# Row mix of a criss-cross attention: two row tiles of 64 keys, then four of 32, with weights dealt out by GpSimd

### What is the reference?

```python
q = x @ Wq + bq; k = x @ Wk + bk; v = x @ Wv + bv        # x: (8, 96, 96, 512); q, k have 64 channels
sv = einsum('bhwc,bgwc->bhwg', q, k)                     # scores along a column, the diagonal masked
sh = einsum('bhwc,bhuc->bhwu', q, k)                     # scores along a row
a = softmax(concatenate([sv, sh], -1))
av, ah = a[..., :96], a[..., 96:]
y = einsum('bhwg,bgwc->bhwc', av, v) + einsum('bhwu,bhuc->bhwc', ah, v)
out = y * gamma + x                                      # float32
```

### What was edited?

The three parts of a row's keys become keys 0, 1 and 2 modulo 3. Parts 0 and 2 of a row lie on 64 adjacent partitions and are multiplied together: rows 0 and 1 side by side on two tiles of 64 rows, then rows 2 and 3. Part 1 of all four rows then goes on four tiles of 32 rows. A mix is thus 8 + 8 + 16 = 32 matmuls in place of 48. To lay the weights out so, GpSimd's one multiplication in place becomes two into a buffer `p_rows` of its own, and the exponentials are kept in plain order. Each row of `xr` is loaded with two DMAs in place of one. In GpSimd's program the sum of operands of a pair now comes before the scaling of the pair's second group.

```diff
-    e_rows = [a.tensor(f"e_rows{i}", [W, PARTS, R, STRIP]) for i in range(GR)]
+    e_rows = [a.tensor(f"e_rows{i}", [W, R, L]) for i in range(GR)]
...
+    p_rows = c.tensor("p_rows", [W, PARTS, P])
...
+    UPPER, LOWER, REST = range(PARTS)
+    X_PART = {UPPER: 0, REST: 1, LOWER: 2}
...
-            sp.dma_start(xr[g % 2][r * STRIP:(r + 1) * STRIP, :, :], x[n].rearrange("(p i) c -> p i c", i=PARTS)).then_inc(
-                xr_loaded[g % 2], 16)
+            keys = x[n].rearrange("(j t) c -> j t c", t=PARTS)
+            even, odd = (slice((r % 2) * 2 * STRIP + at, (r % 2) * 2 * STRIP + at + STRIP) for at in (0, STRIP))
+            if r < 2:
+                sp.dma_start(xr[g % 2][even, 0:2, :], keys[:, 0:2, :]).then_inc(xr_loaded[g % 2], 16)
+                sp.dma_start(xr[g % 2][odd, 0, :], keys[:, 2, :]).then_inc(xr_loaded[g % 2], 16)
+            else:
+                sp.dma_start(xr[g % 2][even, 2, :], keys[:, 0, :]).then_inc(xr_loaded[g % 2], 16)
+                sp.dma_start(xr[g % 2][odd, 1:3, :], keys[:, 1:3, :]).then_inc(xr_loaded[g % 2], 16)
...
             if g >= 2:
-                sp.wait_ge(p_rows_turned, g - 1)
+                sp.wait_ge(p_rows_made, 2 * (g - 1))
...
-            nc.gpsimd.tensor_tensor(e_in[g % 2][:, :, :, :], e_in[g % 2][:, :, :, :],
-                                    factor_t[:, g * R:(g + 1) * R].unsqueeze(1).unsqueeze(3).to_broadcast([W, PARTS, R, STRIP]),
+            else:
+                pool.wait_ge(p_rows_turned, g)
+            exps = e_in[g % 2][:, :, :].rearrange("w r (j t) -> w r t j", t=PARTS)
+            scale = factor_t[:, g * R:(g + 1) * R]
+            nc.gpsimd.tensor_tensor(p_rows[:, 0:2, :].rearrange("w p (r t j) -> w (p r) t j", r=2, t=2), exps[:, :, 0:PARTS:2, :],
+                                    scale.unsqueeze(2).unsqueeze(3).to_broadcast([W, R, 2, STRIP]), ALU.mult).then_inc(p_rows_made, 1)
+            nc.gpsimd.tensor_tensor(p_rows[:, 2, :].rearrange("w (b c j) -> w b c j", b=2, c=2),
+                                    exps[:, :, 1, :].rearrange("w (c b) j -> w b c j", b=2),
+                                    scale.rearrange("w (c b) -> w b c", b=2).unsqueeze(3).to_broadcast([W, 2, 2, STRIP]),
                                     ALU.mult).then_inc(p_rows_made, 1)
...
             if p < PAIRS - 1:
                 normalise_rows(2 * p + 2)
+            sum_operands(p)
+            if p < PAIRS - 1:
                 normalise_rows(2 * p + 3)
-            sum_operands(p)
...
-        def mix_part(g, r, i, k, rows, stop):
+        def mix_part(g, r, i, k, rows, start, stop):
...
-            return nc.tensor.matmul(bank[C_Z[r]][:, k * W:(k + 1) * W], xr[g % 2][rows, i, k * P:(k + 1) * P],
-                                    pt_rows[rows, i, :], start=i == 0 and k == 0, stop=stop,
+            return nc.tensor.matmul(bank[C_Z[r]][:, k * W:(k + 1) * W], xr[g % 2][rows, X_PART[i], k * P:(k + 1) * P],
+                                    pt_rows[rows, i, :], start=start, stop=stop,
                                     skip_group_check=True)
...
-            for i in range(PARTS):
+            for i, pair in ((UPPER, (0, 1)), (LOWER, (2, 3))):
                 for k in range(KC):
-                    for r in range(R):
-                        last = mix_part(g, r, i, k, slice(r * STRIP, (r + 1) * STRIP), i == PARTS - 1)
-                        if i == PARTS - 1 and k == KC - 1:
-                            last.then_inc(row_mixed[r], 1)
+                    for r in pair:
+                        mix_part(g, r, i, k, slice((r % 2) * 2 * STRIP, (r % 2 + 1) * 2 * STRIP), k == 0, False)
+            for k in range(KC):
+                for at, r in enumerate((0, 2, 1, 3)):
+                    last = mix_part(g, r, REST, k, slice(at * STRIP, (at + 1) * STRIP), False, True)
+                    if k == KC - 1:
+                        last.then_inc(row_mixed[r], 1)
```

More of the change, by code:

```diff
@@ L139, in criss_cross_attention @@
     xr = [c.tensor("xr0", [P, PARTS, C])]
-    e_in = [c.tensor(f"e_in{i}", [W, PARTS, R, STRIP]) for i in range(2)]
+    e_in = [c.tensor(f"e_in{i}", [W, R, L]) for i in range(2)]
+    p_rows = c.tensor("p_rows", [W, PARTS, P])
     pt_rows = c.tensor("pt_rows", [P, PARTS, W])
@@ L143, in criss_cross_attention @@
     xr.append(d.tensor("xr1", [P, PARTS, C]))
-    assert PARTS == S and PARTS * STRIP == W
+    assert PARTS == S and PARTS * STRIP == W and R == 4
+    UPPER, LOWER, REST = range(PARTS)
+    X_PART = {UPPER: 0, REST: 1, LOWER: 2}
     w_hi, w_lo, w_sum = [], [], []
@@ L419, in keep_exps @@
             sp.wait_ge(row_exps_made, g + 1)
-            sp.dma_start(e_scratch[g], e_rows[g][:, :, :, :].rearrange("w i r l -> w (i r l)")).then_inc(row_exps_kept, 16)
+            sp.dma_start(e_scratch[g], e_rows[g][:, :, :].rearrange("w r l -> w (r l)")).then_inc(row_exps_kept, 16)
         def load_w_v(k):
@@ L448, in load_exps @@
             if g >= 2:
-                sp.wait_ge(p_rows_turned, g - 1)
-            sp.dma_start(e_in[g % 2][:, :, :, :].rearrange("w i r l -> w (i r l)"), e_scratch[g]).then_inc(
+                sp.wait_ge(p_rows_made, 2 * (g - 1))
+            sp.dma_start(e_in[g % 2][:, :, :].rearrange("w r l -> w (r l)"), e_scratch[g]).then_inc(
                 e_in_loaded[g % 2], 16)
@@ L747, in mix_rows @@
                 pe.wait_ge(row_added, 2 * g)
-            pe.wait_ge(xr_loaded[g % 2], (g // 2 + 1) * R * 16)
-            for i in range(PARTS):
+            pe.wait_ge(xr_loaded[g % 2], (g // 2 + 1) * R * 2 * 16)
+            for i, pair in ((UPPER, (0, 1)), (LOWER, (2, 3))):
                 for k in range(KC):
-                    for r in range(R):
-                        last = mix_part(g, r, i, k, slice(r * STRIP, (r + 1) * STRIP), i == PARTS - 1)
-                        if i == PARTS - 1 and k == KC - 1:
-                            last.then_inc(row_mixed[r], 1)
+                    for r in pair:
[5 more added lines that the diff above has]
+                        last.then_inc(row_mixed[r], 1)
         def turn_factor(i):
@@ L761, in turn_p_rows @@
         def turn_p_rows(g):
-            pe.wait_ge(p_rows_made, g + 1)
+            pe.wait_ge(p_rows_made, 2 * (g + 1))
             if g == 0:
@@ L769, in turn_p_rows @@
             for i in range(PARTS):
-                last = turn(bank[turned_bank(g)][:, i * W:(i + 1) * W], e_in[g % 2][:, i, :, :].rearrange("w r l -> w (r l)"), W)
+                last = turn(bank[turned_bank(g)][:, i * W:(i + 1) * W], p_rows[:, i, :], W)
             last.then_inc(p_rows_turned, 1)
@@ L883, in exp_rows @@
                 row = g * R + r
-                last = nc.scalar.activation(e_rows[g][:, :, r, :],
-                                            bank[A_S[g % len(A_S)]][0:W, r * L:(r + 1) * L].rearrange("w (l i) -> w i l", i=PARTS), ACT.Exp,
+                last = nc.scalar.activation(e_rows[g][:, r, :], bank[A_S[g % len(A_S)]][0:W, r * L:(r + 1) * L], ACT.Exp,
                                             bias=nmax_row[:, row:row + 1], accum_out=sum_row[:, row:row + 1])
```

### Where does the old version spend its time?

How to read it: one execution, slowest core, us unless ns; L and a number is a source line. 1 busy time by engine, 2 the same in 40 slices (tenths; PEclk the granted TensorE clock), 3 DMA queues, 4 the chain that set the end, 5 groups by cost and what they waited for, 6 DMA issues and landing times.

```text
span 470.4 us, 16598 instructions; the slowest of 8 cores (462.2 to 470.4 us)
## 1 busy us (share of the span) xinstructions
PE 449.7 (96%) x5762; PEld 412.6 (88%) x5762; DVE 371.4 (79%) x553; ACT 290.2 (62%) x764; POOL 153.4 (33%) x161
## 2 busy tenths in 40 slices
PE   8999999899989998899999999999999999899996
PEld 4799999578978886789999999999999999899985
DVE  3899999677858876569888878797878888768885
ACT  4589997879969998455535354436354363526361
POOL 6444443964425440214313131313223131313030
PEclk9999999999989998999999999999999999989999
DMA  7999996768856779776979887979888797858262
GB/s 206 313 310 328 303 282 224 159 160 200 211 151 195 220 198 233 187 232 180 261 191 282 167 299 171 294 177 281 196 254 237 220 261 192 261 128 275 62 227 102
DMA packets 40256, 103.84 MB, mean 221 GB/s; under 512 B 6384, under 2 KB 12272, under 8 KB 40176
## 3 DMA queue, kind: packets, MB, share of 16 engines
q1 hardware_dynamic: 40176, 102.79, 77.7%
HBM read 80.35 MB, written 22.41 MB: 218 GB/s over the span
## 4 chain that ended last, share of the span: by engine, by line
PE 90%; issue 4%; DVE 3%; POOL 2%; ACT 0%; DVEq 0%; ACTq 0%; POOLq 0%
PE banks L737 15%; PE banks L724 15%; PE banks L824 14%; PE banks L831 12%; PE banks L825 12%; PE banks L638 4%; PE banks L631 4%; PE banks L614 4%; PE banks L634 4%; PE banks L649 3%; PE banks L619 2%; PE banks L667 2%; POOL k_cols L566 1%; POOL q_cols L565 1%; DVE mixed L1201 1%
## 5 line engine op out<-in xcount | busy, mean ns | idle before, releaser
L824 PE MATMUL banks<-op_hi,w_hi 128*128 128x384 f32 x336 | 118.5, 353 | 2.4 <-DVE mixed L1201 1.5
L825 PE MATMUL banks<-op_hi,w_lo 128*128 128x384 f32 x336 | 114.1, 340 | 0.0
L962 ACT CAST op_hi<-mixed 128x768 fp32r<-128x768 f32 x72 | 60.1, 836 | 69.3 <-PE banks L831 65.6
L724 PE MATMUL banks<-pt_cols,xc 128*64 128x96 f32 x1536 | 76.6, 256 | 8.0 <-issue 6.3
L724 PEld LDWEIGHTS banks<-pt_cols,xc 128*64 128x64 f32 x1536 | 69.0, 143 | 14.1 <-issue 10.1
L737 PEld LDWEIGHTS banks<-pt_rows,xr 32*128 32x128 f32 x2304 | 66.8, 187 | 8.3 <-issue 8.3
L737 PE MATMUL banks<-pt_rows,xr 32*128 32x96 f32 x2304 | 70.8, 273 | 2.1 <-issue 1.6
L824 PEld LDWEIGHTS banks<-op_hi,w_hi 128*128 128x128 f32 x336 | 63.3, 188 | 6.7 <-issue 4.5
L1201 DVE TENSOR_TENSOR mixed<-banks,mixed 128x768 f32<-128x768 f32 x54 | 51.5, 954 | 17.5 <-PE banks L831 17.5
L825 PEld LDWEIGHTS banks<-op_hi,w_lo 128*128 128x128 f32 x336 | 63.6, 189 | 0.0
L590 POOL TENSOR_TENSOR e_in<-e_in,factor_t 96x384 f32<-96x384 f32 x24 | 22.0, 917 | 123.1 <-DMA e_in<-row_exps 110.7
(11 more groups left out here) (86 smaller groups left out, 818.7 us busy)
## 6 DMA issues: line engine op xcount, KB each, us to landing
xc<-x SPq DMA_DIRECT2D x96, 192.0 KB, 4.0
xr<-x SPq DMA_DIRECT2D x96, 192.0 KB, 4.1
xa<-xt SPq DMA_DIRECT2D x22, 768.0 KB, 10.8
mixed<-xt SPq DMA_DIRECT2D x33, 384.0 KB, 6.0
out<-mixed SPq DMA_DIRECT2D x32, 384.0 KB, 5.4
xo<-xt SPq DMA_DIRECT2D x15, 384.0 KB, 5.4
out<-xo SPq DMA_DIRECT2D x15, 384.0 KB, 3.9
row_exps<-e_rows SPq DMA_DIRECT2D x24, 144.0 KB, 4.2
```

Of the source, the lines that this page charges most:

```text
L724: last = nc.tensor.matmul(bank[B_Z[s]][at:at + MIX_COLS, k * H:(k + 1) * H], xc[n % XC][:, k * P + at:k * P + at + MIX_COLS], pt_cols[i % ...
L824: nc.tensor.matmul(y, w_hi[weight][:, k, cols], hi[:, k, :], start=first and k == 0, stop=False, skip_group_check=True)
L825: nc.tensor.matmul(y, w_lo[weight][:, k, cols], hi[:, k, :], start=False, stop=False, skip_group_check=True)
L962: nc.scalar.copy(op_hi[n % HI][:, :, :], operand(p, q)).then_inc(op_hi_made, 1)
```

### How long did it take before?

| | us |
|---|---|
| median of 3 runs | 468.64 (468.25 to 470.75) |
| the profiled execution, its own time | 472.18 |
| its span, slowest core (2) | 470.4 |
| spans of the 8 cores | 462.2 to 470.4 |
| PE busy | 449.7 (96%) |
| PE weight loads busy | 412.6 (88%) |
| VectorE busy | 371.4 (79%) |
| ScalarE busy | 290.2 (62%) |
| GpSimd busy | 153.4 (33%) |
| DMA, q1's share of 16 engines | 77.7% |

### Faster or slower?

The kernel needs nearly the same time, 0.39% less.

The change makes the kernel a little faster: 466.67 us against 468.86 us, medians of 20 runs each; the ratio is 0.9961 (95% interval 0.9946 to 0.9976). The forecast was 472.5 us, slower. In some executions, whatever the kernel, the cores of a die or of both run at a lower granted clock and the kernel takes some per cent longer; the ratios and the mean clocks of this document leave these out. The profiled execution took 467.43 us, with a span of 465.9 us on its slowest core, 4.

A forecast was written before the change was run, and what follows sets the result against it. The prediction took TensorE's chain of waits as the bound, with mixes paced by rounds of weight loads. 468.6 us plus 4.3 us for added tile-shape changes gave 472.9 us; it predicted 472.5 us, 8 times in 10 within 461 to 477 us.

The forecast's parts named there:

- a mix keeps its 24 rounds: TensorE's mix of 96 records: 24 rounds of weight loads before and after, about 0.111 us each, despite a third fewer instructions.
- The rival, that a pair's round falls to 0.083 us: Pairs in the mix: 16 shorter rounds in 24 mixes save 10.8 us, giving 462 us; faster by over 0.5%: 0.29.
- the added change of tile shape costs 0.18 us: Inside each mix on TensorE: one more change of tile shape at 0.18 us, adding 4.3 us over 24 mixes.
- The sum of the mixes alone: Whole kernel: the old 468.6 us plus 4.3 us for changes of tile shape in 24 mixes, 472.9 us.
- the third fewer instructions of a mix: TensorE's mix: a third fewer instructions but no fewer rounds, so no time saved.
- the doubled loads of the rows' x: Loads of `xr`: twice as many, sent a group ahead, should not reach TensorE's chain of waits.
- GpSimd's work: GpSimd's one operation of 0.92 us, with 123 us idle before it, becomes two; should not reach the chain.

### Why was the prediction wrong?

**The main cause.** Before, TensorE ran out of instructions: behind 170 us each core lost 5.2 us in halts where the next block of 256 instructions had not arrived. After, it loses 1.3 us there. This, and a clock that falls less often, outweighs the 4.3 us that the new mix costs. Two parts of the change do it: splitting the loads of the rows' x lets the fetches start sooner, and the mix with fewer instructions runs through a block more slowly.

**That a mix keeps its 24 rounds, right.** A round is the step in which the tiles that stand side by side each load once. The forecast said that a round of weight loads lasts as long as one tile's load of 128 columns, whatever the number of tiles, so that 32 matmuls would be no quicker than 48. The chain of waits shows 3.04 us after and 2.86 us before; the pairs' rounds are 0.112 us, the quartets' were 0.111. The rival, that a pair's round falls to 0.083 us, is refuted. The Trainium skill, TensorE: Matmul & The Clock Gate, section "LDWEIGHTS (loading the stationary operand)", says that it is the columns that matter and not the contraction depth, and gives columns / 1.2 in ns, by which an estimate for 128 columns is 107 ns. The trace agrees, with 0.112 us from round to round at 64 and at 32 rows; the record of a single load lasts 0.187 us.

**That the added change of tile shape costs 0.18 us, right.** The new mix changes once more inside itself, from two tiles of 64 rows to four of 32. 3.04 less 2.86 us is 0.18 us, 4.3 us in 24 mixes; and on core 4 after, the first round behind that change starts 0.290 us behind the round before it, where rounds otherwise follow by 0.112 us. The Trainium skill, TensorEngine Tiling (Array Packing), section "Tiling Modes", says that changing the tiling mode drains TensorE. The trace fits that, with the 0.18 us.

**The sum of the mixes alone, 468.6 + 4.3 = 472.9 us, wrong: this is the step that failed.** It carried the old time over as it was, with what idle time it held, and put two things at nothing: the third fewer instructions of a mix, since the rounds stay, and the doubled loads of the rows' x, which together with GpSimd's work should not reach the chain. In their place the traces show 3.9 us less of halts a core behind 170 us. GpSimd's work did not reach the chain: with all of the change but the mix and the split of the loads, the kernel took 0.9997 of the time before. The loads did, by a way that the forecast had not looked for, through TensorE's instruction fetches, which go over the same DMA engines. With the old mix and everything else of the change, the kernel took 0.9952; the split is all that differs between the two. With the split alone in the old kernel it took 0.9972 (0.9943 to 1.0002). The halts ahead of the first mix of rows, where the form of that mix cannot matter, say the same: between 170 and 188 us they are 1.0 to 1.2 us a core in all five kernels with split loads and 1.8 to 2.3 us in the three without.

That 466.67 us lies inside the forecast's range of 461 to 477 us is luck: the way to the faster side that the forecast named, a shorter round, did not happen.

**How the halt comes about.** Take the block that holds the first mix of rows and ends at record 5,563, medians of the eight cores. It runs from its own first record to the end of its last; the fetch of the next block starts so long after that first record, takes 1.3 us, and 1.4 us later ("restart") the next matmul can follow. Where the border lies is known to a few records only, which is worth up to 0.6 us in the first two columns:

| | block runs for | fetch starts after | + transfer 1.3 + restart 1.4 | short by | halt measured |
|---|---|---|---|---|---|
| before | 4.5 us | 4.0 us | 6.7 us | 2.2 us | 2.3 us |
| old mix, rest of the change | 4.5 | 3.0 | 5.7 | 1.2 | 1.3 |
| before, loads split | 4.5 | 2.6 | 5.3 | 0.8 | 0.4 |
| old mix, loads not split | 4.6 | 3.9 | 6.6 | 2.0 | 2.1 |
| after | 5.8 | 2.4 | 5.1 | none | none |

The old mix executes 192 instructions (96 loads, 96 matmuls) in 2.86 us, 67 in a us; the new one 128 in 3.04 us, 42 in a us. (The restart lies between 1.3 and 1.8 us wherever a core halted there.) So the removed third of the mix's instructions, which the forecast put at nothing, is worth about 2.5 us of halts a core: 3.8 us with the old mix and all else of the change, 1.3 us after. With the mix's own 4.3 us against it, its net is about nothing: 0.9952 of the time before with the old mix, 0.9961 with the new. With the new mix for the first group alone the halt behind that mix was gone from seven cores and 0.3 us on the eighth; with the old mix for the first group alone the halts behind 199 us stayed away, and those of 188 to 199 us were 1.0 us.

**The account, by sizes.** Mixes +4.3 us; halts -3.9 us; clock, (0.9989 - 0.9953) x 467 us = -1.7 us, an estimate that takes all time at the lower clock as lost in proportion; together -1.3 us on a mean core, where -2.2 us was measured on the slowest. The metric takes the slowest of eight, and halts and falls scatter: over the runs before the slowest core was 3.5 us above the median core on one chip and 4.1 us on another, over the runs after 1.8 us (medians). The mean core's span, 463.9 and 465.6 us before on those chips and 463.2 us after, fits a gain of this size on a mean core.

That TensorE stops at the border of an instruction block, and not at a piece of work or its data, is shown: 64 instructions added at the very start of the old kernel moved the halt from the column mix into the row mix, to the same record, 5,563, and moved the later halts as well. That it goes on when the block has arrived is read from the traces, where every halt at that border ends 1.3 to 1.8 us behind the end of a fetch. The Trainium skill, Runtime: NRT & Kernel Launch, section "Instruction fetch mechanics", describes blocks of 16 KiB or 256 instructions, fetched through a DMA queue while the block before runs. The trace agrees, with 49 fetches in 0.80 MB. That section calls the cost of a border "mostly hidden"; here the borders behind 170 us cost 5.2 us a core, and the measurement decides.

**Open.** The fall of the clock goes with the halts in the means over all runs (0.9950 to 0.9955 with the long halts, 0.9989 and 0.9992 with the short ones), but core 4 before halted for 2.8 us with no fall behind it, core 4 after fell behind a wait for data, and no run held one fixed and moved the other. How much of the 0.5% is the split's alone is open as well: with the old mix and GpSimd's new work it took the ratio from 0.9997 to 0.9952, two intervals that just touch, and the fetch's wait from 3.9 to 3.0 us in the median, with cores that overlap; in the old kernel it brought 0.9972 and took the wait from 4.0 to 2.6 us on cores that do not. Why smaller loads let a fetch start sooner, by their size or by the order in which they are queued, was not taken apart; what is shown is that the split does it.

### What carries over to other kernels?

A chain of waits that says "TensorE" from end to end can still hold halts: look for "issue" between products with no wait between them, and count the instructions up to them. Behind the first mix of rows, with the DMA engines full, 67 instructions in a us outran the fetches and 42 did not; at such a point fewer instructions or smaller transfers can be worth time, even if no product becomes shorter. Slower streams are not safe from it: the mixes of columns, 96 instructions in 2.2 us, still halt for 0.9 us a core near 180 us after the change, where the next fetch starts 4.4 us late. When two matmul shapes are compared, put beside the rounds both the changes of shape (0.18 us each here) and the instructions that each shape spends.

### What did the runs show of the hardware that was not expected?

- A shift of TensorE's instruction stream by 64 moved its halts and raised those behind 199 us from 1.0 to 3.7 us a core, and all behind 170 us from 5.2 to 6.6 us, with not one product of the work changed.
- Before, a fetch waits for its start from 0.3 us (near 437 us; on core 4 the DMA engines were 5% busy there) to 8.1 us (near 399 us, 93% busy), medians of the cores; 346 of the 392 transfers themselves take 0.9 to 1.5 us.
- Weight loads in different row tiles start together: the starts within a round are 6 to 8 ns apart, the rounds 0.112 us, with two tiles as with four.
- Splitting each 192 KB load of 6 KB a partition into one of 128 KB and one of 64 KB brought the landing from 4.1 us before to 2.8 and 2.6 us after.
